# A pre-norm block of FFN, linear attention and FFN on one Trainium2 core: two of the first FFN's products in float32r from high and low parts

### Which function is being tuned?

```python
# x: (8, 1024, 256) float32; LN is a layer norm without gain or bias
def ffn(x):                      # W_r, W_k, W_v: 256 x 256; mu_r, mu_k: 256
    x_prev = concatenate([zeros, x[:, :-1]], axis=1)
    xr = mu_r * x + (1 - mu_r) * x_prev
    xk = mu_k * x + (1 - mu_k) * x_prev
    r = sigmoid(xr @ W_r.T)
    k_act = square(relu(xk @ W_k.T))
    return r * (k_act @ W_v.T)

x = x + 0.5 * ffn(LN(x))         # FFN 1
x = x + attention(LN(x))         # causal linear attention, 16 heads of 16, then Wo,
                                 # a residual inside it and a layer norm with gain
x = x + 0.5 * ffn(LN(x))         # FFN 2, the same weights
```

### What was edited?

In steps 7 to 31 the R product of FFN 1, and in steps 7 to 30 its V product, run in float32r. Both operands are split: ACT copies the float32 value into a float32r tile (the high part), and POOL subtracts it from the float32 value into a second one (the low part). Each product becomes the sum of high by high, high by low and low by high, so four float32 products become twelve float32r products of the same shape. The two weights are split once, during the first rounds; xr and the squared keys are split in each step. In the loop the lists of PE, ACT, DVE and POOL are reordered. K of FFN 1, all of FFN 2 and attention stay in float32.

```diff
+            return ctx.enter_context(nc.sbuf_tensor(name, [P, 2, *shape], F32R))
...
+        wr_s, wv_s = (sb_split(n, CI, D) for n in ("wr_s", "wv_s"))
+        weight_high, weight_split = sem("weight_high"), sem("weight_split")
+        f1.split = {"xr": sb_split("f1_xr_s", CI, 2, P), "ka": sb_split("f1_ka_s", CI, 2, P)}
+        f1.split_steps = {"xr": (7, 31), "ka": (7, 30)}
+        f1.high = {n: sem(f"f1_{n}_high") for n in f1.split}
+        f1.low = {n: sem(f"f1_{n}_low") for n in f1.split}
...
+            def split_products(out_of, lhs_of, rhs_of):
+                terms = [(hl, hr, ci) for hl, hr in ((0, 0), (0, 1), (1, 0)) for ci in range(CI)]
+                for n, (hl, hr, ci) in enumerate(terms):
+                    last = mm(out_of, lhs_of(hl, ci), rhs_of(hr, ci), start=n == 0, stop=n == len(terms) - 1)
+                return last
+            def split_weights_ready():
+                pe.wait_ge(weight_split, 2)
+            def operand_ready(f, name, k):
+                if name in f.split and is_split(k, f.split_steps[name]):
+                    pe.wait_ge(f.low[name], since(f.split_steps[name], k))
+                else:
+                    pe.wait_ge(f.s[name], upto(k))
...
-                pe.wait_ge(f.s["xr"], upto(k))
+                operand_ready(f, "xr", k)
                 if f is f1 and isinstance(k, int) and k == 0:
                     pe.wait_ge(w_ready, 2)
                 for p in range(2):
+                    if "xr" in f.split and is_split(k, f.split_steps["xr"]):
+                        last = split_products(psR[:, p, :], lambda h, ci: f.split["xr"][:, h, ci, p, :],
+                                              lambda h, ci: wr_s[:, h, ci, :])
+                        continue
...
-                pe.wait_ge(f.s["ka"], upto(k))
+                operand_ready(f, "ka", k)
...
+                    if "ka" in f.split and is_split(k, f.split_steps["ka"]):
+                        last = split_products(psV[:, p, :], lambda h, ci: f.split["ka"][:, h, ci, p, :],
+                                              lambda h, ci: wv_s[:, h, ci, :])
+                        if p == 1:
+                            last.then_inc(f.s["vp"], 1)
+                        continue
...
                 stage(ffn_K, 5, f2, S_out, 2)
+                stage(k_transpose, 2, A_out, -1)
                 stage(ffn_R, 5, f2, tanh_f1, 4)
-                stage(k_transpose, 2, A_out, -1)
                 stage(ffn_K, 0, f1, relu_f2, -5)
...
+            def high_weight(dst, src, ready, count):
+                act.wait_ge(ready, count)
+                activation(dst[:, 0], src[:], ACT.Copy).then_inc(weight_high, 1)
+            def high_part(k, q, f, name, product):
+                act.wait_ge(f.s[name], upto(k))
+                if has(k - 1):
+                    act.wait_ge(f.s[product], upto(k - 1))
+                activation(f.split[name][:, 0], f.full[name][:, q], ACT.Copy).then_inc(f.high[name], 1)
...
             def body(stage):
+                stage(r_tanh, 6, f2)
                 stage(k_relu, 1, f1)
-                stage(r_tanh, 6, f2)
                 stage(k_square, 1, f1)
                 stage(block_diagonal_k, 3)
-                stage(normalise_x, 0)
+                stage(high_part, 1, f1, "ka", "vp")
                 stage(normalise_x2, 5)
                 stage(exp_k, 2)
                 stage(mask_v, 2)
                 stage(previous_part, 5, f2, psT2)
                 stage(evacuate_output, 4)
                 stage(r_tanh, 1, f1)
+                stage(normalise_x, 0)
                 stage(exp_q, 2)
                 stage(previous_part, 0, f1, psT1)
                 stage(k_relu, 5, f2)
                 stage(k_square, 5, f2)
                 stage(normalise_x1, 1)
                 stage(evacuate_h2T, 1)
+                stage(high_part, 0, f1, "xr", "rp")
             def drain():
                 k_relu(31, 1, f1)
@@ -1416,16 +1486,16 @@
...
                 stage(mix, 1, f1, psT1, "xr", 1, mur, "rp")
                 stage(y_statistics, 5)
                 stage(centre_y, 5)
-                stage(x_statistics, 0)
                 stage(x2_sum, 5)
                 stage(x2_statistics, 5)
                 stage(q_feature, 3)
                 stage(v_bias, 2)
+                stage(x_statistics, 0)
                 stage(k_bias, 2)
                 stage(q_bias, 2)
                 stage(gate, 6, f2)
+                stage(normalise_output, 4)
                 stage(mask_state, 3)
-                stage(normalise_output, 4)
                 stage(k_feature, 2)
                 stage(causal_mask, 3)
@@ -1585,6 +1655,17 @@
...
+            def low_weight(n, dst, src):
+                pool.wait_ge(weight_high, n + 1)
+                g_.tensor_tensor(dst[:, 1], src[:], dst[:, 0].bitcast(F32), ALU.subtract).then_inc(weight_split, 1)
+            def low_part(k, q, f, name):
+                pool.wait_ge(f.high[name], since(f.split_steps[name], k))
+                g_.tensor_tensor(f.split[name][:, 1], f.full[name][:, q], f.split[name][:, 0].bitcast(F32),
+                                 ALU.subtract).then_inc(f.low[name], 1)
...
                 stage(y_factors, 5)
+                stage(low_part, 1, f1, "xr")
+                stage(x2_factors, 5)
                 stage(x_factors, 0)
-                stage(x2_factors, 5)
+                stage(low_part, 1, f1, "ka")
+                stage(states, 3)
+                stage(x3_sum, 6)
                 stage(x1_and_beta, 3)
-                stage(x3_sum, 6)
-                stage(states, 3)
                 stage(x1_sum, 1)
                 stage(h2_and_bo, 2)
                 stage(x1_factors, 1)
```

More of the change, by code:

```diff
@@ L6 @@
 F32 = mybir.dt.float32
+F32R = mybir.dt.float32r
 ALU = mybir.AluOpType
@@ L49, in sb, with sb_split @@
             return ctx.enter_context(nc.sbuf_tensor(name, list(shape), F32))
+        def sb_split(name, *shape):
+            return ctx.enter_context(nc.sbuf_tensor(name, [P, 2, *shape], F32R))
         def sem(name):
@@ L105, in macaron_program @@
         f1, f2 = ffn_buffers("f1"), ffn_buffers("f2")
+        wr_s, wv_s = (sb_split(n, CI, D) for n in ("wr_s", "wv_s"))
[4 more added lines that the diff above has]
+        f1.low = {n: sem(f"f1_{n}_low") for n in f1.split}
+        f1.full = {"xk": f1.xk, "xr": f1.xr, "ka": f1.ka}
+        f2.split = {}
+        f2.split_steps = {}
+        f2.high = {n: sem(f"f2_{n}_high") for n in f2.split}
+        f2.low = {n: sem(f"f2_{n}_low") for n in f2.split}
+        f2.full = {"xk": f2.xk, "xr": f2.xr, "ka": f2.ka}
         x_in = sb("x_in", P, NT, 2, D)
@@ L233, in upto, with is_split, since @@
             return min(k, LAST) + 1 if isinstance(k, int) else k + 1
+        def is_split(k, steps):
+            return not isinstance(k, int) or steps[0] <= k <= steps[1]
+        def since(steps, k):
+            return k - steps[0] + 1
         block = ctx.enter_context(nc.Block())
@@ L725, in fill @@
                 ffn_V(6, 0, f1, gate_f2, -5)
+                split_weights_ready()
                 output_product(3, 1, O_out, 0)
@@ L960, in fill @@
                 mask_v(2, 0)
+                high_weight(wr_s, wrT, w_ready, 2)
                 k_relu(4, 0, f1)
@@ L967, in fill @@
                 exp_q(2, 0)
+                high_weight(wv_s, wvT, wv_ready, 1)
                 normalise_x2(0, 0)
@@ L1012, in fill @@
                 exp_q(5, 1)
+                high_part(7, 1, f1, "xr", "rp")
                 evacuate_h2T(6, 0)
             def body(stage):
+                stage(r_tanh, 6, f2)
                 stage(k_relu, 1, f1)
-                stage(r_tanh, 6, f2)
                 stage(k_square, 1, f1)
                 stage(block_diagonal_k, 3)
-                stage(normalise_x, 0)
+                stage(high_part, 1, f1, "ka", "vp")
                 stage(normalise_x2, 5)
@@ L1659, in fill @@
                 x1_and_beta(2, 0)
+                low_weight(0, wr_s, wrT)
                 x_factors(6, 0)
@@ L1667, in fill @@
                 x1_and_beta(3, 1)
+                low_weight(1, wv_s, wvT)
                 x3_sum(0, 0)
@@ L1695, in drain @@
                 y_factors(27, 1)
+                low_part(31, 1, f1, "xr")
                 x1_and_beta(29, 1)
```

### What does the profiler show before the change?

One profiled execution on the slowest core, in us unless ns is written; L12 is line 12 of the kernel. 1 busy time (PEld: TensorE's weight loads), 2 busy tenths in 40 slices (PEclk: granted clock), 3 DMA queues, 4 the chain that ended last, 5 costly groups with the idle time before them and its releaser, 6 DMA issues.

```text
span 690.1 us, 28746 instructions
## 1 busy us (share of the span) xinstructions
PE 673.0 (98%) x11139; PEld 588.3 (85%) x11139; DVE 497.6 (72%) x1458; ACT 437.7 (63%) x1121; POOL 374.8 (54%) x704
## 2 busy tenths in 40 slices
PE   8799999999999999999999999999999999999997
PEld 7688888887888888888888888888888888888875
DVE  4657766776777777777777777787777778777673
ACT  4566665765667666676767667676766767664633
POOL 4834544563555665555565556566555656644431
PEclk9999999999999999999999999999999999999999
DMA  6110001111110011111011111101111110101201
GB/s 174 58 19 10 11 10 40 20 29 36 40 38 18 24 36 36 38 38 38 9 33 36 36 38 38 38 8 35 36 36 38 38 32 13 35 19 25 58 2 46
DMA packets 64681, 23.56 MB, mean 34 GB/s; under 512 B 46592, under 2 KB 64640, under 8 KB 64640
## 3 DMA queue, kind: packets, MB, share of 16 engines
q1 hardware_dynamic: 63936, 22.83, 13.6%
q10 hardware_dynamic: 704, 0.16, 0.1%
HBM read 12.36 MB, written 10.62 MB: 33 GB/s over the span
## 4 chain that ended last, share of the span: by engine, by line
PE 93%; DVE 2%; POOL 1%; issue 1%; ACT 1%; DMA 1%; SPq 0%; DVEq 0%; POOLq 0%; ACTq 0%
PE bank_K L390 16%; PE bank_R L390 16%; PE bank_V L390 15%; PE bank_R L537 8%; PE bank_B L390 8%; PE bank_T L459 7%; PE bank_B L576 5%; PE bank_A L570 5%; PE bank_A L390 4%; PE bank_B L605 4%; PE bank_K L554 2%; PE bank_B L459 2%; DMA wr_raw<-in_L_ffn_W_r_dram 1%; PE bank_A L544 1%; ACT f_w L860 0%
## 5 line engine op out<-in xcount | busy, mean ns | idle before, releaser
L860 ACT ACTIVATE f_w<-bank_T,omuk 128x256 f32<-128x256 f32 x128 | 53.6, 470 | 121.9 <-PE bank_T L459 121.9
L390 PE MATMUL bank_K<-f_xk,wkT 128*128 128x256 f32 x512 | 122.7, 383 | 2.3 <-DVE f_xk L1181 2.3
L390 PE MATMUL bank_R<-wrT,f_xr 128*128 128x256 f32 x512 | 123.2, 384 | 0.7 <-DVE f_xr L1181 0.7
L390 PE MATMUL bank_V<-wvT,f_ka 128*128 128x256 f32 x508 | 120.6, 380 | 0.0
L1592 POOL TENSOR_TENSOR x<-x_in,f_t 128x512 f32<-128x512 f32 x32 | 40.7, 1272 | 137.6 <-DVE f_t L1191 137.6
L390 PEld LDWEIGHTS bank_K<-f_xk,wkT 128*128 128x128 f32 x512 | 93.4, 192 | 16.3 <-issue 3.1
L390 PEld LDWEIGHTS bank_R<-wrT,f_xr 128*128 128x128 f32 x512 | 95.8, 192 | 13.3 <-DVE f_xr L1181 0.9
L390 PEld LDWEIGHTS bank_V<-wvT,f_ka 128*128 128x128 f32 x508 | 92.0, 190 | 10.7 <-issue 0.4
L1181 DVE SCALAR_TENSOR_TENSOR f_xk<-bank_T,muk,f_w 128x256 f32<-128x256 f32 x128 | 55.9, 478 | 25.3 <-ACT f_w L860 23.9
L1191 DVE SCALAR_TENSOR_TENSOR f_t<-f_th,bank_V 128x512 f32<-128x512 f32 x63 | 43.0, 682 | 29.7 <-ACT f_th L887 13.3
L537 PE MATMUL bank_R<-h2T,wkvq 128*32 128x128 f32 x2048 | 62.5, 274 | 0.0
(11 more groups left out here) (133 smaller groups left out, 1377.6 us busy)
## 6 DMA issues: line engine op xcount, KB each, us to landing
x_in<-in_L_attn_x_dram SPq DMA_DIRECT2D x32, 256.0 KB, 2.8
out_dram<-x SPq DMA_DIRECT2D x31, 256.0 KB, 2.1
v_scratch<-vaug SPq DMA_DIRECT2D x64, 34.0 KB
vbd<-v_scratch SPq DMA_DIRECT2D x128, 16.0 KB, 2.2
wk_raw<-in_L_ffn_W_k_dram SPq DMA_DIRECT2D x1, 256.0 KB, 3.7
wr_raw<-in_L_ffn_W_r_dram SPq DMA_DIRECT2D x1, 256.0 KB, 4.5
wv_raw<-in_L_ffn_W_v_dram SPq DMA_DIRECT2D x1, 256.0 KB, 4.8
wq_raw<-in_L_attn_Wq_dram SPq DMA_DIRECT2D x1, 256.0 KB, 3.1
```

The lines of the kernel that those rows point to most:

```text
L390: last = mm(out_of, lhs_of(ci), rhs_of(ci), start=ci == 0, stop=ci == CI - 1)
L860: last = activation(f.w[:, i, ci, :, 1:], ps[:, ci], ACT.Identity, scale=omu[:, ci:ci + 1])
```

### How long did it take before?

| | |
|---|---|
| median of 3 runs | 689.64 us (689.17 to 690.23) |
| the profiled execution | 691.84 us |
| its span | 690.1 us |
| PE busy | 673.0 us (98%), 11139 matmul records |
| PE weight loads busy | 588.3 us (85%) |
| DVE busy | 497.6 us (72%) |
| ACT busy | 437.7 us (63%) |
| POOL busy | 374.8 us (54%) |
| chain that ended last, share of PE | 93% |
| DMA | 23.56 MB, mean 34 GB/s |

### Did it help?

The edit saved 1.5% of the run time.

The kernel after the change takes 677.97 us (677.85 to 680.3, four runs) against 689.4 us (688.45 to 690.23, four runs) before. The ratio is 0.9845, with a 95% interval of 0.9827 to 0.9863, so the change makes the kernel faster by about 11.4 us (9.4 to 11.9 us by the interval).

The account below looks back on a forecast made before the run. The prediction took TensorE to bound the kernel: 689.6 us, less 17.6 us for cheaper R and V products, plus 2 us for waits not hidden, gave 674 us, with a range of 665 to 685 us.

Parts of the forecast that it names:

- The bound: In the loop TensorE bounds the kernel, its slices reading 9 tenths; its gain or loss there passes nearly in full into the end.
- The rate: In R and V of FFN 1, a float32r product is one record of one cycle a column, 107 ns for 256 columns.
- the strongest counter-case: R and V records stream at two cycles a column, 216 ns; kernel ends near 732 us; slower by over 0.2% got 0.11.
- twenty-four at 114 ns are 2.74 us. The saving is 0.72 us a step: R and V of a step: 24 float32r products replace 3.46 us of float32; about 17.6 us saved for 25 R and 24 V.
- The allowance of 2 us for waits: Ahead of R and V: 2 us in all for copy and subtraction waits that the new order doesn't hide.
- the room: Off the path, per step of about 20 us, ACT can take 1.2 us of copies and POOL 2.5 us of subtractions.
- the sum: Whole kernel: 689.6 us less 17.6 us saved on R and V, plus 2 us of waits, gives 674 us.

### Why the prediction came out as it did

**The bound was right.** The prediction said that TensorE bounds the loop and that what it gains there arrives nearly in full. With the products alone put back to float32, and all of the added work kept, the kernel took 689.48 us against 689.0 us for the kernel before on the same chip (ratio 1.001, 0.999 to 1.003). So the main cause of the measured 11.4 us is the product: twelve float32r records of 128x128 by 256 columns took 1.43 us where eight float32 records took 1.73 us. A round of the loop fell from 20.20 to 19.61 us, twice the 0.30 us, and in the loop TensorE still waited for no other engine.

**The rate was right, and the strongest counter-case did not occur.** The prediction took one record of one cycle a column at 2.4 GHz for each float32r product of 256 columns, from no row that showed it, and priced the other way, two cycles a column and 216 ns, at 732 us. The record cost 119 ns. That this choice was right was not worked out beforehand from anything in the trace.

**The mis-sized term is "twenty-four at 114 ns are 2.74 us. The saving is 0.72 us a step".** The records took 119 ns, 2.85 us for the 24, and the saving was 0.59 us a step. Over the 49 products that is 14.5 us, not 17.6 us. The 114 ns came from float32 records of 128 columns, which stream for as many cycles and load as many columns; it was read as eight starts within 0.8 us, rounded to tenths. In the chain of waits that same group takes 0.89 us, 111 ns a record. But what that row shows is more likely the weight load than the stream that the prediction took it for. A float32r record of 128 moving columns, with half the cycles to stream behind the same full load, had the same 111 ns. With the load cut to 64 columns and all 256 columns streamed it was 117 ns, and with both cut 60 ns. So a full float32r record is held mostly by its stream, with the load close behind, and costs 119 ns, of which 107 ns are one cycle a column; the 12 ns more are measured and not explained. The Trainium skill, "TensorE: Matmul & The Clock Gate", section "LDWEIGHTS (loading the stationary operand)", gives a load as its columns over 1.2, which is 107 ns for 128; the 111 ns measured here are 4 ns above it.

**The allowance of 2 us for waits had the right size by luck.** It was meant for the some 2 us of copy and subtraction ahead of R and V. No such wait came, with the new order or with the old one (679.33 us, ratio 0.985, against 677.97 us, ratio 0.9845). What was lost lay in the first pass through the loop, where TensorE stood on issue for 3.0 us, against 1.5 us in the kernel with float32 products, and in the tail, for 0.6 us. That leaves 14.5 - 1.5 - 0.6 = 12.4 us, where the spans of these two kernels differ by 10.3 us. Of the rest, 1.3 us were lost before any float32r product ran, most of it in slower transposes at the very start; under 1 us stays open, and it was not shown what the stops on issue are. The medians say 11.4 us, with an interval of 9.4 to 11.9 us. A part of the spread between executions goes with the clock that TensorE was granted: of 13 executions of the kernel before, the fastest, 685.72 us, had a mean clock of 1.000 of full speed, and the slowest, 692.03 us, 0.993. The kernel after took 677.85 us at 0.997 and 680.3 us at 0.992.

**ACT and POOL did have the room, with a side effect that the sum left out.** The copy took 0.62 to 0.65 us and the subtraction 1.28 us, as the rows of neighbours had said. But DVE's busy time rose by 15.5 us with no instruction added. The min-max on VectorE that makes the q features, with two operands in SBUF, went from 658 to 1211 ns on average. From the timeline of the kernel after:

```profile
307.79 1.27 POOL L1666 TENSOR_TENSOR f_xr_s<-f_xr,f_xr_s 128x512 fp32r<-128x512 f32 x1 [1.61 <-ACT f_xr_s L935]
...
308.16 1.45 DVE L1311 SCALAR_TENSOR_TENSOR qf<-yq,eq 128x512 f32<-128x512 f32 x1
```

The subtraction ends at 309.06 us and the min-max at 309.61 us, 0.55 us later, nearly as if it had begun only then. The Trainium skill, "SBUF — State Buffer", section "SBUF: two separate sides", says that a VectorE instruction with two SBUF inputs and a GpSimd instruction that reads SBUF exclude each other for their whole length. This row agrees. It cost the kernel nothing that shows, since VectorE is not on the path: the kernel with the split and float32 products has the same longer min-max (1240 ns) and the time of the kernel before.

### What carries over to other kernels?

Where one engine is busy 100% of a loop, price a change by that engine's own stream alone. Take a record's price from a record with the same load and the same moving columns, well inside its group, and check it against the length of a round; rounded starts gave 114 ns here where 111 ns were true, and neither was the price of the record wanted, 119 ns. Three float32r products in place of one float32 product gain only 17% of it here (1.43 against 1.73 us); at the 107 ns of the bare stream it would be 26%, and the 12 ns on each record take the rest. Before going on to take more work off the bounding engine, add up what it covers: here leaving out another eight records a round brought 0.54 us of 0.95 us, because ScalarE's chain from the FFN 2 transposes to attnT (2.4 us) had been covered by R, V and four transposes (3.29 us) and then no longer was.

### What did the hardware show that was not expected?

- A float32r record with 128 stationary and 256 moving columns costs 119 ns, and cutting the load to 64 columns brings it only to 117 ns; with 128 moving columns it costs 111 ns behind a full load and 60 ns behind half a load.
- In the first pass through the loop TensorE stood for 1.3 and 1.7 us (kernel after), with nothing that the profile shows to wait for, and not in later passes. With float32 products it was 1.0 and 0.6 us. In the kernel before, one such stop of 1.8 us was followed by a product at 1.2 GHz. The length of the stop alone doesn't decide that: with half the weight load one of 2.1 us was not followed by the lower clock.
- One VectorE instruction nearly doubled in length (658 to 1211 ns) because a subtraction on GpSimd now lies beside it. In the old order with the same split another one was hit: the min-max for the key features took 1402 ns where it takes 282 ns in the new order. What lay beside it there was not the split's subtraction but the old residual addition on GpSimd of 1.28 us (316.51 to 317.79 us, the min-max 316.54 to 317.94 us), so a new order can bring such a meeting about without any added work.
